# Seven groups in flight in the aggregation stage of a graph network, and the self-interaction of the destination nodes moved into it

**Trace summary.** One profiled execution on the slowest core, in us unless ns is written; L12 is line 12 of the kernel. 1 busy time (PEld: TensorE's weight loads), 2 busy tenths in 40 slices (PEclk: granted clock), 3 DMA queues, 4 the chain that ended last, 5 costly groups with the idle time before them and its releaser, 6 DMA issues. The chain is left out here.

```text
span 3264.9 us, 51793 instructions
## 1 busy us (share of the span) xinstructions
PE 2622.7 (80%) x13118; PEld 1916.0 (59%) x13118; DVE 2095.3 (64%) x6509; ACT 1497.9 (46%) x3212; POOL 1488.7 (46%) x1382
## 2 busy tenths in 40 slices
PE   1878878887887888888836777777749999999996
PEld 1546545555554655555525666666637777777774
DVE  2777877777777787787745444444426666666664
ACT  1655665665665566566513222222214444444442
POOL 3544544554454454455303333333335555555554
PEclk9888998998898899899856555555569999999998
DMA  5444544444454454445513333333234444444443
GB/s 171 134 141 129 155 133 140 147 147 136 137 156 133 134 159 135 132 146 151 115 46 113 102 111 108 111 112 113 98 88 118 123 127 129 130 130 131 131 131 67
DMA packets 263809, 412.18 MB, mean 126 GB/s; under 512 B 90418, under 2 KB 106456, under 8 KB 263554
## 3 DMA queue, kind: packets, MB, share of 16 engines
q1 hardware_dynamic: 171298, 239.85, 25.2%
q0 software_dynamic: 49280, 73.66, 9.5%
q10 hardware_dynamic: 43200, 98.32, 7.7%
HBM read 274.14 MB, written 152.10 MB: 131 GB/s over the span
## 5 line engine op out<-in xcount | busy, mean ns | idle before, releaser
L542 PE MATMUL banks<-r,w_sb 80*96 80x512 f32 (+1 forms) x500 | 289.7, 700 | 202.2 <-DVE p_s L706 200.2
L526 POOL TENSOR_TENSOR r<-q,half 128x4 f32<-128x4 f32 x100 | 113.4, 1134 | 551.2 <-DVE q L830 550.6
L1007 POOL DMA_INDIRECT x<-x1d,tidx x200 | 197.3, 986 | 312.2 <-ACT x1d L1077 264.5
L542 PEld LDWEIGHTS banks<-r,w_sb 80*96 80x96 f32 (+1 forms) x500 | 89.1, 191 | 352.5 <-DVE p_s L706 244.7
L502 POOL DMA_INDIRECT xg<-in_x,sidx x208 | 208.5, 1002 | 152.5 <-DVE z L738 58.4
L1136 DVE SCALAR_TENSOR_TENSOR uu<-xd,banks 128x320 f32<-128x320 f32 x100 | 44.2, 484 | 318.1 <-PE banks L1053 318.1
L1244 POOL DMA_INDIRECT xg<-x,sidx x208 | 204.4, 982 | 71.6 <-issue 60.6
L502 POOL DMA_INDIRECT xg<-in_x,didx x208 | 204.6, 984 | 57.7 <-issue 57.7
L1260 POOL DMA_INDIRECT out_rows<-od,tidx x200 | 198.8, 994 | 66.1 <-issue 66.1
L1035 PE MATMUL banks<-agg,sel 128*128 128x164 f32 x400 | 162.3, 508 | 79.7 <-ACT agg L1065 79.2
L1065 ACT ACTIVATE agg<-banks 128x164 f32<-128x164 f32 x200 | 61.5, 308 | 341.0 <-PE banks L1035 311.8
(11 more groups left out here) (233 smaller groups left out, 7794.6 us busy)
## 6 DMA issues: line engine op xcount, KB each, us to landing
ybc<-edge_rows SPq DMA_DIRECT2D x250, 192.0 KB, 4.5
ybc<-edge_rows SPq DMA_DIRECT2D x150, 256.0 KB, 4.0
xn<-in_x SPq DMA_DIRECT2D x100, 320.0 KB, 3.8
x<-x1n ACTq DMA_DIRECT2D x100, 320.0 KB, 3.1
out_rows<-outn ACTq DMA_DIRECT2D x100, 320.0 KB, 2.8
dline<-dst_line SPq DMA_DIRECT2D x100, 256.0 KB, 3.6
xd_rows<-xg SPq DMA_DIRECT2D x50, 320.0 KB, 2.2
h_rows<-h_sb ACTq DMA_DIRECT2D x50, 320.0 KB, 2.3
```

What stands on the lines that cost most here:

```text
L542: last = pe.matmul(E(u, bank)[0:w.shape[1], 0:GROUP], w, rhs, start=(n == 0), stop=(n == len(mms) - 1))
L1007: pool.indirect_dma_start(out=x1, in_=x1d[u][:, t, :], in_offset=None, out_offset=bass.IndirectOffsetOnAxis(ap=tidx[u][:, t:t + 1], axis=0 ...
```

**Old kernel.**

| what | before |
| --- | --- |
| time, median of 3 runs (range) | 3269.19 us (3266.0 to 3271.73) |
| the profiled execution: time, span | 3266.72 us, 3264.9 us |
| TensorE, VectorE, ScalarE, GpSimd busy | 2622.7, 2095.3, 1497.9, 1488.7 us |
| mean granted TensorE clock | 0.828 of full speed |
| moved by DMA | 412.18 MB, mean 126 GB/s |
| 2600 to 2800 us: TensorE's matmul lines added up, and busy together | 277.5 us, 196.6 us |

**Task.**

```python
# layer 0, per edge: a tensor product, an attention weight alpha, values h
agg = jax.ops.segment_sum(alpha * h, dst, num_segments=n)
out = node + jnp.concatenate([agg_s @ Wps, ...agg_v, Wpv...], axis=-1)
x = _layernorm(x + out)
# layer 1, per edge: messages m0_a, m0_b, m1_a, m1_b from x[src]
agg = jax.ops.segment_sum(msg, dst, num_segments=n) / np.sqrt(AVG_DEG)
out_s = agg_s @ W2_s / np.sqrt(96.0)
out_v = jnp.einsum('nmc,mk->nkc', agg_v, W2_v) / np.sqrt(96.0)
out_s = out_s + s @ Wsc_s / np.sqrt(MUL0)                        # self-interaction
out_v = out_v + jnp.einsum('nmc,mk->nkc', v, Wsc_v) / np.sqrt(MUL1)
scalars = silu(out_s[:, :64]); gated = out_v * silu(out_s[:, 64:96])[:, :, None]
x = _layernorm(x + node_features + concat([scalars, gated]))
```

**Patch.** The aggregation stage no longer uses `staggered`. Each engine's program is a list of parts per half turn, and each part acts on the group that is so many half turns behind: loads 0, selection 1, tile sums 2, division and projection 3, residual and statistics 4, scaling 5, self-interaction 6. The PSUM banks are split by part in place of by group. The store to x1_dst is issued from SyncE's queue in place of ScalarE's. The self-interaction of the destination nodes (eight transposes, two copies, two products per tile, two copies) moves from the last stage to this one; the result is stored to self_rows (512 x 192 floats a group) and loaded in the last stage, where one addition reads it from SBUF in place of two that read PSUM. Parts whose body is as before are left out.

```diff
+def halves(eng, iters, behind, half):
+    late = (behind + 1) // 2
+    def turn(i):
+        for u in range(2):
+            half(i, u)
+    for i in range(late + 1):
+        turn(i)
+    with eng.Fori(late + 1, iters) as i:
+        turn(i)
+    for i in range(iters, iters + late):
+        turn(i)
+def in_turn(i, u):
+    def at(behind, part, *more):
+        v = u - behind
+        if not isinstance(i, int) or 0 <= i + v // 2 < ITERS:
+            part(i + v // 2, v % 2, *more)
+    return at
+def wait_before(eng, sem, i, u):
+    eng.wait_ge(sem, 2 * i + u + 1)
...
+    self_rows = nc.dram_tensor("self_rows", [GROUPS, P, TG * MSG], F32).ap()
...
+            ld3, xd3, st3, sf3 = ([sem(f"a0_{n}{u}") for u in range(2)] for n in ("ld", "xd", "st", "sf"))
+            LOAD, SELECT, TILES_3, PROJECT, SUM, SCALE, SELF = range(7)
...
+                    def load(i, u):
+                        g1 = bass.ds(2 * i + u, 1)
...
+                    def store_x1(i, u):
+                        sp.wait_ge(s3["x1_ready"], new(i, u))
+                        sp.dma_start(x1_dst[bass.ds(2 * i + u, 1)].rearrange(group), x1d[u][:].rearrange(flat)).then_inc(st3[u], 16)
+                    def store_self(i, u):
+                        sp.wait_ge(s3["self_sb"], new(i, u))
+                        sp.dma_start(self_rows[bass.ds(2 * i + u, 1)].rearrange(group), selfo[u][:].rearrange(flat)).then_inc(sf3[u], 16)
+                    def period(i, u):
+                        at = in_turn(i, u)
+                        at(LOAD, load)
+                        at(PROJECT, load_x)
+                        at(SCALE, store_x1)
...
+                    def period(i, u):
+                        at = in_turn(i, u)
+                        at(SUM, root)
+                        at(SCALE, scatter)
...
+                    def tile(i, u, t):
+                        n = 8 * i + 4 * u + t
+                        o = psum[t % 2][:, 0:AGG]
+                        prev = agg[u][:, t - 1, :] if t else agg[1 - u][:, TG - 1, :]
+                        if t == 0:
+                            pe.wait_ge(s3["e_sb"], new(i, u))
+                            pe.wait_ge(s3["sel_sb"], new(i, u))
+                        if not isinstance(n, int) or n >= 2:
+                            pe.wait_ge(s3["agg_sb"], n)
+                        pe.matmul(o, sel[u][:, 0, t, :], e[u][:, t, :], start=True, stop=False)
+                        pe.wait_ge(s3["agg_sb"], n + 1)
+                        pe.matmul(o, sel[u][:, 1, t, :], prev, start=False, stop=True).then_inc(s3["agg_ps"], 1)
...
+                    def turned(i, u):
+                        pe.wait_ge(s3["nrm_sb"], new(i, u))
+                        wait_before(pe, s3["Ts_sb"], i, u)
+                        wait_before(pe, s3["Tv_sb"], i, u)
...
+                    def project(i, u):
+                        wait_before(pe, s3["u_ready"], i, u)
+                        pe.wait_ge(s3["Ts_sb"], new(i, u))
+                        pe.wait_ge(s3["Tv_sb"], new(i, u))
...
+                    def self_turned(i, u):
+                        pe.wait_ge(s3["x1_ready"], new(i, u))
+                        wait_before(pe, s3["self_sb"], i, u)
+                        for bank, c, n, done in ((6, 0, P, "N_s"), (7, CS, 96, "N_v")):
+                                last = pe.transpose(psum[bank][0:n, t * P:(t + 1) * P], x1d[u][:, t, c:c + n], id_sb[:])
+                            last.then_inc(s3[done], 1)
+                    def self_product(i, u):
+                        pe.wait_ge(s3["Ns_sb"], new(i, u))
+                        pe.wait_ge(s3["Nv_sb"], new(i, u))
+                        for t in range(TG):
+                            o = psum[6 + t // 2][:, (t % 2) * MSG:(t % 2 + 1) * MSG]
+                            ee = slice(t * P, (t + 1) * P)
+                            pe.matmul(o[:, 0:96], Ns[u][:, ee], W("self_s"), start=True, stop=False, skip_group_check=True)
+                            last = pe.matmul(o[:, 96:192], Nv[u][:, ee], W("self_v"), start=False, stop=True, skip_group_check=True)
+                        last.then_inc(s3["self_ps"], 1)
+                    def period(i, u):
+                        at = in_turn(i, u)
+                        at(TILES_3, tile, 0)
+                        at(SELF, self_turned)
+                        at(PROJECT, turned)
+                        at(TILES_3, tile, 1)
+                        at(SELF, self_product)
+                        at(TILES_3, tile, 2)
+                        at(PROJECT, project)
+                        at(TILES_3, tile, 3)
...
+                    def tile(i, u, t):
+                        if t == 0:
+                            wait_old(act, s3["nrm_sb"], i, u)
...
+                    def scale(i, u):
+                        act.wait_ge(s3["shift"], new(i, u))
+                        act.wait_ge(st3[u], 16 * i + 16)
+                        act.wait_ge(sc3[u], 64 * i + 16)
+                        wait_old(act, s3["N_s"], i, u)
+                        wait_old(act, s3["N_v"], i, u)
...
+                    def self_turned(i, u):
+                        wait_old(act, s3["self_ps"], i, u)
+                        act.wait_ge(s3["N_s"], new(i, u))
+                        nc.scalar.activation(Ns[u][:], psum[6][:, :], ACT.Copy).then_inc(s3["Ns_sb"], 1)
+                        act.wait_ge(s3["N_v"], new(i, u))
+                        nc.scalar.activation(Nv[u][:], psum[7][0:96, :], ACT.Copy).then_inc(s3["Nv_sb"], 1)
+                    def self_out(i, u):
+                        act.wait_ge(s3["self_ps"], new(i, u))
+                        act.wait_ge(sf3[u], 16 * i + 16)
+                        for m in range(2):
+                            last = nc.scalar.activation(selfo[u][:, 2 * m:2 * m + 2, :].rearrange("p t f -> p (t f)"),
+                                                        psum[6 + m][:, 0:2 * MSG], ACT.Copy)
+                        last.then_inc(s3["self_sb"], 1)
+                    def period(i, u):
+                        at = in_turn(i, u)
+                        at(TILES_3, tile, 0)
+                        at(SELF, self_turned)
+                        at(PROJECT, turned)
+                        at(TILES_3, tile, 1)
+                        at(SCALE, scale)
+                        at(TILES_3, tile, 2)
+                        at(SELF, self_out)
+                        at(TILES_3, tile, 3)
...
+                    def period(i, u):
+                        at = in_turn(i, u)
+                        at(PROJECT, normalise)
+                        at(SUM, residual)
+                        at(SELECT, select)
+                        at(SUM, shifted)
+                        at(TILES_3, target)
...
                         if k == 3:
                             wait_old(sp, s4["u_ready"], i, u)
                             sp.dma_start(x1d[u][:].rearrange(flat), x1_dst[g1].rearrange(group)).then_inc(xd4[u], 16)
+                            wait_old(sp, s4["o_sb"], i, u)
...
-                        if k == 6:
-                            pe.wait_ge(xd4[u], 16 * i + 16)
-                            for bank, c, n, done in ((3, 0, P, "N_s"), (0, CS, 96, "N_v")):
-                                pe.sem_inc(go, 1)
-                                for t in range(TG):
-                                    last = pe.transpose(B(u, bank)[0:n, t * P:(t + 1) * P], x1d[u][:, t, c:c + n], id_sb[:])
-                                last.then_inc(s4[done], 1)
...
-                        if k == 8:
-                            pe.wait_ge(s4["Ns_sb"], new(i, u))
-                            pe.wait_ge(s4["Nv_sb"], new(i, u))
-                            for t in range(TG):
-                                o = B(u, 3 if t < 2 else 0)[:, (t % 2) * MSG:(t % 2 + 1) * MSG]
-                                ee = slice(t * P, (t + 1) * P)
-                                pe.matmul(o[:, 0:96], Ns[u][:, ee], W("self_s"), start=True, stop=False, skip_group_check=True)
-                                last = pe.matmul(o[:, 96:192], Nv[u][:, ee], W("self_v"), start=False, stop=True, skip_group_check=True)
-                            last.then_inc(s4["self_ps"], 1)
...
-                        if k == 6:
-                            act.wait_ge(s4["N_s"], new(i, u))
-                            wait_old(act, s4["self_ps"], i, u)
-                            nc.scalar.activation(Ns[u][:], B(u, 3)[0:P, :], ACT.Copy).then_inc(s4["Ns_sb"], 1)
-                            act.wait_ge(s4["N_v"], new(i, u))
-                            nc.scalar.activation(Nv[u][:], B(u, 0)[0:96, :], ACT.Copy).then_inc(s4["Nv_sb"], 1)
...
-                            dve.wait_ge(s4["self_ps"], new(i, u))
+                            dve.wait_ge(sf4[u], 16 * i + 16)
-                            for n in range(2):
-                                last = v.tensor_tensor(o_sb[u][:, 2 * n:2 * n + 2, :].rearrange("p t f -> p (t f)"),
```

(150 more changed lines are left out.)

98 lines of the change are left out of this document (6 added, 92 removed).

**Estimate beforehand.** It took TensorE to bound the last stage and waits between engines, not one engine, the aggregation stage. 3269 - 155 (last stage) - 25 (aggregation stage) + 10 (filling and draining) gave about 3100 us, range 3020 to 3180.

**After the run.** Run time went down by 9.9%.

2944.3 us, median of 4 runs (2943.58 to 2945.24), against 3269.18 us before: ratio 0.9007, 95% interval 0.8991 to 0.9022, 325 us less. The forecast was 3100 us with 3020 to 3180 as its range: the direction held, the gain was nearly twice as large as forecast (325 us in place of 169).

The account below looks back on a forecast made before the run.

Parts of the forecast that it names:

- The aggregation stage is bound by no engine: Aggregation stage: TensorE busy 142 of 200 us at clock 0.52, DVE 98; engines wait for one another; fuller TensorE gains clock.
- 12.8 us a group, 25 us saved in the stage: Aggregation stage: from 13.3 us a group to 12.8 with the moved work, 25 us saved.
- the right ring: Aggregation stage: loop from last sum through DVE's 6.5 us, 2 us of scaling and next copies, 11 to 12 us.
- a margin: Aggregation stage: the forecast expected 12.8 us a group, above its loop of 11 to 12 us.
- TensorE needs about 9 us a group at full clock: Aggregation stage with the moved self-interaction: TensorE about 9 us a group at full clock, 15 us at half.
- The last stage falls from 16.7 to 13.6 us a group: Last stage: TensorE stays the bound, needing 13.2 us plus some idle time; 3.1 us less a group, 155 us saved.
- an average overlap of 0.71: Last stage: removed lines of 54.2 us taken at 0.71, giving 38 us for 12 groups, 3.2 us each.
- The new load hides: Last stage: the new load of 393 KB a group falls on DMA queues at 0.45 of their time.
- Filling and draining seven groups: Aggregation stage: filling and draining the longer pipeline of seven groups gives back 10 us.
- The other side: Clock stays half, aggregation 17 us a group, last stage keeps 16.5: 3440 us; held unlikely, slower 0.04.

**Why the forecast had the direction right and the size wrong.**

The forecast was 3100 us, with 3020 to 3180 as its range. The time fell by 325 us, to 2944 us. The main cause is the new order of the aggregation stage. With that order alone, and the self-interaction left where it was, the kernel took 2988.6 us: the stage fell from 708 to 430 us, 278 us less. That kernel also has the PSUM banks split by part and the store to x1_dst issued from SyncE's queue; what these two are worth alone was not tried. In the timeline of the kernel before, that store's issue, 0.34 us, lay in TensorE's wait of 1.63 us. The move by itself explains the rest: in the new order it costs 27 us in the aggregation stage (457 against 430) and brings 71 to 72 in the last (774 against 845).

The order works through two things at once. It closes gaps, and a TensorE with fewer gaps was granted its full clock. The second part has a bound of its own: with 24 unused products a group put into the two gaps of the old order, the clock went from 0.52 to 0.98 and the kernel took 3147.5 us, 119 us less. That is the clock less whatever the added products cost, so at least 117 of the stage's 278 us can be had from the clock alone, and at most 161 need the order as well. How much the new order would give at half clock was not tried.

Two errors of the forecast had opposite signs: it put 25 us on the aggregation stage, which gave 251, and 155 us on the last stage, which gave 71. The second made up for a part of the first: by luck the total is off by less than the first term alone.

Point by point:

- *The aggregation stage is bound by no engine, its engines wait for one another, and TensorE's clock will rise when it is fuller.* Right. The clock went from 0.52 to 1.00, a projection record from 446 to 288 ns. The moved products, which the forecast had in it, aren't needed for it. With the order alone TensorE was busy 151 of 200 us at 0.94.
- *12.8 us a group, 25 us saved in the stage.* This is the step that failed; measured were 8.16 us and, with the tail of the stage, 251 us. (The 13.3 us a group that it started from were whole groups counted in 200 us; the selections give 13.05.) The forecast saw the right ring (the last sum, VectorE's 6.5 us, scaling, the next copies) but put the scaling in it and came to 11 to 12 us, then added a margin. In the kernel the scaling acts on the group whose statistics were made one half turn earlier, so it waits for nothing in its own period. Put into the same period, with all else as changed, a group takes 9.97 us in place of 8.16, and the kernel 3037.8 us; the scaling itself takes 1.75 us. Even that ring was forecast too long by 1 to 2 us, and the margin on top of it had no row behind it.
- *TensorE needs about 9 us a group at full clock with the moved work.* It was 7.7 us (187.67 of 200 us, times 8.16). Too high: the forecast's own rows give 142.21 / 15 = 9.5 us at half clock, so about 4.7 at full clock, and with its 3.2 us for the moved work 7.9. The 9 us hid that TensorE's and VectorE's own times (7.7 and 6.6 us a group) would allow 8 us.
- *The last stage falls from 16.7 to 13.6 us a group, 155 us saved.* The mechanism was right, the term mis-sized: 16.25 to 14.83 us, 71 us. The removed lines were worth 3.2 us by an average overlap of 0.71; TensorE's busy time fell by 2.3 us (0.983 of 16.25 to 0.925 of 14.83). These short products overlap more than the average: the two self products of a tile come every 0.45 us in the timelines of both kernels, 1.8 us for four tiles, where 0.71 of their lines over the forecast's 12 groups gave 2.4 (their 104 records each, eight a group, are 13 groups). The 16.7 us it started from were 12 whole groups counted in 200 us, 0.45 us above what the selections give. The idle time also grew, from 0.3 to 1.1 us a group, where the forecast allowed 0.4: with less to do, TensorE reaches its wait for VectorE's products (12.7 us in 200 us, 3.4 before).
- *The new load hides.* Right: with the load left out the kernel took 2943.0 us.
- *Filling and draining seven groups gives back 10 us.* Wrong in sign: from the last selection of the stage to the next stage's first it took 57 us against 68, and the first selection starts at the same time as before.
- *The other side: the clock stays at half, and the stage takes 17 us a group.* It didn't occur. Even with the move alone in the old order the clock was 0.87 and a group took 13.38 us, though in that kernel the loads were also stuck behind a store.

**What to carry to other kernels.**

When a stage shows TensorE at half clock and waiting, price its work at both clocks: if the waits can be filled, its own time can fall by nearly half as well (from 9.3 to 5.8 us a group here with the order alone), and a cheap test is to put unused products into its longest gaps. The Trainium skill, TensorE: Matmul & The Clock Gate, section "Loop structure matters more than you think", says that the loop nest decides whether matmuls stay at the full clock; the order alone moved it from 0.52 to 0.94 here. In a pipeline written as periods, list for each part the group it acts on before you add up a ring: only waits on the same period's results belong in it, and one more group in flight can take a whole part out of it. Size removed products by the change that they make in the engine's combined busy time, not by their lines.

**What the runs showed of the hardware that was not expected.**

TensorE stayed at the 1.2 GHz level through the old aggregation stage while busy 142 of 200 us and with no wait over 2.4 us (granted clock 0.52). With unused products in the gaps it was busy 148 of 200 us, its waits a half microsecond shorter on average, and it was at the 2.4 GHz level for nearly all of the time (0.98). In the same 200 us it ran 1121 products in place of 553.

GpSimd's first scatter of a group took longer after the change. Timeline of the kernel after, in the last stage:

```profile
2608.13 0.94 DVE L1538 TENSOR_TENSOR o_sb<-agg,selfo 128x768 f32<-128x768 f32 x1
2608.18 1.81 POOL L1391 DMA_INDIRECT out_rows<-od,tidx  x1 [0.30 <-issue]
...
2610.29 1.01 POOL L1391 DMA_INDIRECT out_rows<-od,tidx  x1 [0.30 <-issue]
```

It takes 1.81 us beside VectorE's addition of two SBUF tiles, the next one 1.01. Before, that addition read one operand from PSUM, and none of the 200 scatters took over 1.07 us. The Trainium skill, GPSIMD Engine Reference, section "1. Specifications", says that GpSimd shares its SBUF interfaces with VectorE and contends with VectorE instructions that have two SBUF inputs; the trace agrees. With the load of the self-interaction left out, and the addition of two SBUF tiles kept, the mean of the scatters in 200 us stayed at 1202 ns (993 before the change), so the load is not the reason. It cost no time here, as GpSimd was busy only 134 of 200 us.
